# Embedding, recurrent layer and first router in one block, with mixing vectors multiplied into the projection weights

## What was changed

One function `front` with one block takes the place of `embed`, `rwkv` and the first call of `route`. Its TensorE, ScalarE and VectorE streams are written out for all four sequences. It works by half sequences (4 tiles, index `q`) in the embedding and in both layer norms. Sequences 2 and 3 are embedded between the steps of the recurrences of sequences 0 and 1, and the router's normalisation, transposes and logits of sequence b-1 come between the projections of sequences b and b+1. The three mixed inputs are gone: W is multiplied once by the mixing vector and once by one minus it (12 small ScalarE operations), and each projection sums four products, two with the transposed input and two with the same input one token earlier, where it had two. The affine multiplication moves from GpSimd to VectorE; the standardisation, and the router's normalisation, from VectorE to ScalarE. Square roots become Exp of a multiple of Ln. The expert weights are now loaded from the start of `dispatch_top2`.

```diff
-def embed(nc, st, tok_ids, emb, pos, alpha, beta, constants):
-def rwkv(nc, st, decay, bonus, mix_k, mix_v, mix_r, wk, wv, wr, wo):
+def front(nc, st, tok_ids, emb, pos, alpha, beta, constants, decay, bonus, mix_k, mix_v, mix_r, wk, wv, wr, wo, w_router, r_bias, xn_dram):
+        ORDER = [("X", 0, q) for q in range(Q)]
+        for b in range(B):
+            if b < B - 1:
+                ORDER += [("X", b + 1, q) for q in range(Q)]
+            if b > 0:
+                ORDER += [("R", b - 1, q) for q in range(Q)] + [("L", b - 1, 0)]
+        ORDER += [("R", B - 1, q) for q in range(Q)] + [("L", B - 1, 0)]
+        AT = {u: t for t, u in enumerate(ORDER)}
...
         def col(i, c):
             return cols[:, i * C + c:i * C + c + 1]
...
-            def mix_in(s, b):
-                dve.wait_ge(xt_ready, (b + 1) * Q)
-                s.mark(dve.tensor_tensor(dif[:, 0:S], xt_now(0), xt_before(0), ALU.subtract))
-                s.step(dve.tensor_tensor(dif[:, S:2 * S], xt_now(1), xt_before(1), ALU.subtract))
-                need(dve, projected, b * (C * U))
-                for i in range(3):
-                    for c in range(C):
-                        last = dve.scalar_tensor_tensor(out=mixed(i, c), in0=dif[:, c * S:(c + 1) * S], scalar=col(i, c),
-                                                        in1=xt_before(c), op0=ALU.mult, op1=ALU.add)
-                    last.then_inc(mix_ready, 1)
...
         @block.gpsimd
         def _(pool):
+            pool.wait_ge(idx_in, 16)
+            for n in range(NT):
+                pool.indirect_dma_start(out=tile_of(n), out_offset=None, in_=emb,
+                                        in_offset=bass.IndirectOffsetOnAxis(ap=tok_idx[:, n:n + 1], axis=0),
+                                        ).then_inc(rows_in[n // HT], 16)
...
+            def turn(kind, b, q, src, ready):
+                half, c = q // C, q % C
+                pe.wait_ge(ready, 2 * b + half + 1)
+                t = AT[kind, b, q]
+                take_bank(t)
+                for j in range(HT):
+                    n = half * HT + j
+                    last = pe.transpose(bank(t)[:, j * P:(j + 1) * P], src[:, n * D + c * P:n * D + (c + 1) * P], ident[:, :])
+                last.then_inc(t_made, 1)
             def project(b, d):
                 for i in range(3):
-                    if d == 0:
-                        pe.wait_ge(mix_ready, b * 3 + i + 1)
                     for m in range(NC):
                         k = d * U + i * NC + m
+                        if i == 0 and d == 0:
+                            pe.wait_ge(t_read, AT["X", b, (m + 1) * C - 1] + 1)
                         need(pe, kvr_ready, b * (C * U) + k - 1)
-                        for c in range(C):
-                            last = pe.matmul(ps_p[:, (k % 2) * CHUNK:(k % 2 + 1) * CHUNK], weight(i, c, d * P, P),
-                                             mixed(i, c, m * CHUNK, CHUNK), start=(c == 0), stop=(c == C - 1))
+                        terms = [(fold(i, when, c, d * P, P), xt_of(b, c, when, m * CHUNK, CHUNK)) for when in range(2) for c in range(C)]
+                        for x, (lhs, rhs) in enumerate(terms):
+                            last = pe.matmul(ps_p[:, (k % 2) * CHUNK:(k % 2 + 1) * CHUNK], lhs, rhs,
+                                             start=(x == 0), stop=(x == len(terms) - 1))
                         last.then_inc(projected, 1)
             def output(b):
                 pe.wait_ge(gated_ready, (b + 1) * C)
                 for g in range(G):
+                    need(pe, added, (b - 1) * G + g + 1)
                     for j in range(2):
                         n = 2 * g + j
                         for d in range(C):
...
                                              start=(d == 0), stop=(d == C - 1))
                     last.then_inc(out_ready, 1)
+            def route(b):
+                for q in range(Q):
+                    turn("R", b, q, xr, xr_ready)
+                t = AT["L", b, 0]
+                take_bank(t)
+                pe.wait_ge(t_read, t)
+                for n in range(TB):
+                    for c in range(C):
+                        last = pe.matmul(bank(t)[:, n * E:(n + 1) * E], xrt[:, c * S + n * P:c * S + (n + 1) * P],
+                                         router[:, c * E:(c + 1) * E], start=(c == 0), stop=(c == C - 1))
+                last.then_inc(t_made, 1)
+            pe.wait_ge(ident_made, 2)
+            for q in range(Q):
+                turn("X", 0, q, xn, xn_ready)
             pe.wait_ge(w_in, 16 * 9)
+            pe.wait_ge(folds, 3 * 2 * C)
             project(0, 0)
+            for b in range(B):
+                if b > 0:
                     output(b - 1)
                 project(b, 1)
+                if b < B - 1:
+                    for q in range(Q):
+                        turn("X", b + 1, q, xn, xn_ready)
+                if b > 0:
+                    if b == 1:
+                        pe.wait_ge(later_in, 16 * (len(constants) + 2))
+                    route(b - 1)
+                if b < B - 1:
                     project(b + 1, 0)
             output(B - 1)
+            route(B - 1)
...
+            def standardise(q):
+                act.wait_ge(y_scale, q + 1)
+                for n in range(q * HT, (q + 1) * HT):
+                    last = act.activation(tile_of(n), tile_of(n), ACT.Identity, scale=y_rec[:, n:n + 1], bias=y_off[:, n:n + 1])
+                last.then_inc(z_ready, 1)
+            def normalise_router(q):
+                act.wait_ge(r_scale, q + 1)
+                need(act, xr_stored[q % 2], q // 2 * 16)
+                if q >= 2:
+                    act.wait_ge(t_made, AT["R", q // 2 - 1, Q - 1] + 1)
+                for n in range(q * HT, (q + 1) * HT):
+                    at = (n % TB) * D
+                    last = act.activation(xr[:, at:at + D], tile_of(n), ACT.Identity, scale=r_rstd[:, n:n + 1], bias=r_off[:, n:n + 1])
+                last.then_inc(xr_ready, 1)
...
             def take_turned(b):
+                need(act, projected, (b - 1) * (C * U))
                 for q in range(Q):
...
+            root_h = lambda q: inverse_root(q, h_stat, h_mv, h_log, h_logged, h_rstd, h_root)
+            deviation(0)
+            standardise(0)
+            deviation(1)
             act.wait_ge(w_in, 16 * 9)
             act.activation(neg_w[:, :], cols[:, 4 * C:5 * C], ACT.Exp).then_inc(decay_ready, 1)
+            act.wait_ge(rest_ready, 1)
+            root_h(0)
+            standardise(1)
+            normalise(0)
+            for i in FOLDED:
+                for c in range(C):
+                    act.activation(fold(i, 0, c, 0, D), weight(i, c, 0, D), ACT.Copy,
+                                   scale=rest_of_one[:, i * C + c:i * C + c + 1]).then_inc(folds, 1)
+                    act.activation(fold(i, 1, c, 0, D), weight(i, c, 0, D), ACT.Copy, scale=col(i, c)).then_inc(folds, 1)
+            deviation(2)
+            root_h(1)
+            normalise(1)
+            take_turned(0)
+            deviation(3)
+            standardise(2)
+            standardise(3)
+            take_projected(0, 0, 0)
+            take_projected(0, 0, 1)
+            for q in (2, 3):
+                inverse_root(q, h_stat, h_mv, h_log, h_logged, h_rstd, h_root)
+            take_projected(0, 0, 2)
+            for b in range(B):
+                wkv_exps(b, 0)
+                take_projected(b, 1, 0)
+                if b < B - 1:
+                    normalise(2 * b + 2)
+                    normalise(2 * b + 3)
+                take_projected(b, 1, 1)
+                guess_inverse(b, 0)
+                take_projected(b, 1, 2)
+                if b < B - 1:
                     take_turned(b + 1)
+                if b > 0:
+                    for q in (2 * b - 2, 2 * b - 1):
+                        inverse_root(q, r_stat, r_mv, r_log, r_logged, r_rstd, r_root)
+                    for q in (2 * b - 2, 2 * b - 1):
+                        normalise_router(q)
+                    take_routed(b - 1)
+                if b < B - 2:
+                    for q in (2 * b + 4, 2 * b + 5):
+                        deviation(q)
+                wkv_exps(b, 1)
+                if b < B - 2:
+                    for q in (2 * b + 4, 2 * b + 5):
+                        standardise(q)
+                if b < B - 1:
+                    take_projected(b + 1, 0, 0)
+                    take_projected(b + 1, 0, 1)
+                guess_inverse(b, 1)
+                if b < B - 2:
+                    for q in (2 * b + 4, 2 * b + 5):
+                        inverse_root(q, h_stat, h_mv, h_log, h_logged, h_rstd, h_root)
+                if b < B - 1:
+                    take_projected(b + 1, 0, 2)
+            for q in (HQ - 2, HQ - 1):
+                inverse_root(q, r_stat, r_mv, r_log, r_logged, r_rstd, r_root)
+                normalise_router(q)
+            take_routed(B - 1)
...
```

(184 more changed lines are left out.)

308 lines of the change are left out of this document (125 added, 183 removed).

## What the kernel has to compute

```python
y = emb[x] + pos_enc
h = alpha * ((y - mean(y)) / (std(y, ddof=1) + 1e-6) + beta)

def recurrent(x):                       # x = layernorm(h)
    xs = shift_by_one_token(x)          # first token: zeros
    xk = x * time_mix_k + xs * (1.0 - time_mix_k)
    xv = x * time_mix_v + xs * (1.0 - time_mix_v)
    xr = x * time_mix_r + xs * (1.0 - time_mix_r)
    K, V, R = xk @ Wk.T, xv @ Wv.T, xr @ Wr.T
    # per channel, over time, with the running maximum pp:
    #   y   = (exp(pp-p)*aa + exp(U+k-p)*v) / (exp(pp-p)*bb + exp(U+k-p)),  p = max(pp, U+k)
    #   aa  = exp(pp+w-p2)*aa + exp(k-p2)*v;  bb likewise without v;  pp = p2 = max(pp+w, k)
    return (sigmoid(R) * wkv(K, V)) @ Wo.T

h = h + recurrent(layernorm(h))
x = layernorm(h)
logits = x @ Wr_router + br             # then the top 2 of 8 experts, attention, a second mixture
```

## Where the time went without the edit

| | us |
|---|---|
| median of 3 runs | 2047.3 (2045.08 to 2047.36) |
| the profiled execution's own time | 2045.9 |
| its span | 2044.3 |
| busy in the span: PE / DVE / ACT / POOL | 1586.1 / 1321.4 / 957.1 / 406.3 |
| busy from 0 to 72 us (most of the embedding): PE / DVE / ACT | 0.00 / 48.72 / 2.13 |
| busy from 345 to 385 us: PE / DVE / ACT | 12.65 / 30.53 / 8.75 |
| busy from 385 to 422 us: PE / DVE / ACT | 28.05 / 15.78 / 8.46 |

### Its profile

The page is one execution under the profiler, slowest core; times in us unless marked ns, Lnnn a source line. Parts: engine busy times, 40 slices in busy tenths (PEclk is TensorE's granted clock), DMA queues, the critical chain, the costliest instruction groups (busy, mean ns, idle before and its releaser), DMA issues. The chain is left out here.

```text
span 2044.3 us, 30432 instructions
## 1 busy us (share of the span) xinstructions
PE 1586.1 (78%) x8582; PEld 905.4 (44%) x8592; DVE 1321.4 (65%) x2576; ACT 957.1 (47%) x1236; POOL 406.3 (20%) x645
## 2 busy tenths in 40 slices
PE   0056553657999976898999999999999996438992
PEld 0023322657999973452333232332333226428992
DVE  5779989653444435557888787888888816472223
ACT  0144443202444435554777676776777771103440
POOL 7300000002555541001111111111111200003550
PEclk9978676757999998898999999999999998558996
DMA  4000000342222227661222223332222132501225
GB/s 116 21 0 0 0 0 0 103 144 76 70 70 71 69 63 196 143 148 39 51 49 51 51 53 55 64 70 51 50 50 55 67 114 79 197 0 50 72 69 180
DMA packets 88347, 143.45 MB, mean 70 GB/s; under 512 B 19636, under 2 KB 49076, under 8 KB 88052
## 3 DMA queue, kind: packets, MB, share of 16 engines
q1 hardware_dynamic: 71144, 91.79, 18.3%
q0 software_dynamic: 17072, 50.09, 7.9%
HBM read 87.30 MB, written 48.50 MB: 66 GB/s over the span
## 5 line engine op out<-in xcount | busy, mean ns | idle before, releaser
L1864 DVE TENSOR_REDUCE mx<-at_pr 128x2 f32<-128x512 f32 x960 | 607.7, 685 | 96.6 <-PE at_pr L1752 96.3
L1831 ACT ACTIVATE at_ex<-at_pk 128x1024 f32<-128x1024 f32 x512 | 496.4, 1021 | 187.1 <-PE at_pk L1766 183.5
L1752 PE MATMUL at_pr<-at_k,at_q 96*128 96x512 bf16 x960 | 335.1, 389 | 12.6 <-issue 6.7
L1766 PE MATMUL at_pk<-at_q,at_k 108*128 108x512 bf16 x1024 | 306.9, 383 | 0.9 <-ACT at_ex L1831 0.2
L1776 PE MATMUL at_pv<-at_ex,at_v 128*32 128x512 f32 x2048 | 275.7, 610 | 0.6 <-ACT at_ex L1831 0.6
L934 POOL DMA_INDIRECT x_xin<-xn,x_rows_now x112 | 108.3, 967 | 614.5 <-DVE x_rows_now L1012 581.9
L977 PE MATMUL x_ph<-x_xt,x_w_now 128*128 128x128 f32 x1792 | 221.9, 278 | 0.0
L977 PEld LDWEIGHTS x_ph<-x_xt,x_w_now 128*128 128x128 f32 x1792 | 212.8, 195 | 0.1
L986 PE MATMUL x_py<-l_w_sb,x_hidt 128*128 x896 | 211.9, 380 | 0.0
L1752 PEld LDWEIGHTS at_pr<-at_k,at_q 96*128 96x128 bf16 x960 | 95.5, 100 | 259.0 <-DVE mx L1864 157.8
L1065 ACT ACTIVATE x_w_now<-l_w_sb 128x1024 f32 x112 | 118.2, 1057 | 149.2 <-PEq L47 130.3
(11 more groups left out here) (264 smaller groups left out, 1868.1 us busy)
## 6 DMA issues: line engine op xcount, KB each, us to landing
l_w_sb<-in_L_ffn_W SPq DMA_DIRECT2D x32, 512.0 KB, 9.8
qk_groups<-qk_parts SPq DMA_DIRECT2D x32, 384.0 KB, 4.6
at_q<-qk_groups SPq DMA_DIRECT2D x96, 128.0 KB, 4.0
at_k<-qk_groups SPq DMA_DIRECT2D x96, 128.0 KB, 5.8
xn<-g_xn SPq DMA_DIRECT2D x8, 1024.0 KB, 5.0
c_y<-y POOLq DMA_DIRECT2D x16, 512.0 KB, 5.4
contexts<-at_raw POOLq DMA_DIRECT2D x31, 256.0 KB, 3.4
at_v<-v_all SPq DMA_DIRECT2D x16, 272.0 KB, 6.7
```

Source lines behind the costliest of these rows:

```text
L1752: pe.matmul(ps_r[:, r * CHUNK:(r + 1) * CHUNK], qs[u][0:QROWS, j * S + t * P:j * S + (t + 1) * P], ks[u][0:QROWS, j * S + half * CHUNK:j * ...
L1766: last = pe.matmul(ps_k[:, j * CHUNK:(j + 1) * CHUNK], ks[u][:, j * S + kt * P:j * S + (kt + 1) * P], qs[u][:, j * S + half * CHUNK:j * S ...
L1831: act.activation(ex[:, at:at + 2 * CHUNK], ps_k[:, pair * 2 * CHUNK:(pair + 1) * 2 * CHUNK], ACT.Exp).then_inc(exp_done, 1)
L1864: dve.tensor_reduce(mx[:, to:to + 2], ps_r[:, r * CHUNK:(r + 1) * CHUNK] .rearrange("p (k c) -> p k c", c=KEYS), AX_X, ALU.max).then_inc(m ...
```

## A guess before measuring

The prediction took TensorE as the new bound, 63 us a sequence plus some 10 for ScalarE's order; the front ends at 351 against 415.9, so 2047 - 65 = 1982 us, 8 times in 10 between 1950 and 2012.

## Measured

The kernel now needs 3.0% less time.

| | us |
|---|---|
| kernel before, median | 2046.19 (2038.89 to 2047.36, 4 runs) |
| changed kernel, median | 1983.88 (1980.07 to 1987.93, 4 runs) |
| ratio | 0.9703, 95% interval 0.9672 to 0.9734 |
| span of the profiled execution, before / after | 2044.3 / 1986.3 |

The change makes the kernel 3.0% faster, about 62 us; 1982 was forecast. Here the front is cut into three stages in both kernels: up to the first scan, to the last gated output, and to the router's last logits. First the windows view of the kernel before, then that of the changed kernel (start:end, length, busy time of PE, PEld, DVE, ACT, POOL, granted clock, DMA share, GB/s).

The account below looks back on a forecast made before the run.

Parts of the forecast that it names:

- VectorE bounds the recurrence before, at 201.79 of 228 us busy: Recurrent stage of the kernel before: VectorE is the bound, busy 201.79 of 228 us, TensorE 123.28 at granted clock 0.74.
- The recurrence starts once the first sequence is embedded, and the first half-projection ends at 62: Head of the front: recurrence starts once sequence 0 is embedded; first half-projection ends at 62 us.
- The first sequence's output begins at 116, and then come periods of 73: Recurrence: the first sequence's output can begin at 116 us, and two periods of 73 bring 262.
- TensorE becomes the bound: Recurrence after the change: output 10, two half-projections 42, input transposes 4, router 3.5 + 4 make 63 us a sequence.
- ScalarE's order adds some 10 us a sequence: Recurrence: router normalisation and copies precede the second half's exponentials, and TensorE has only two projection banks; some 10 us.
- The router costs 3.5 + 4 us of TensorE a sequence: Router inside the recurrence: takes 3.5 + 4 us of TensorE's 63 us a sequence.
- The front ends at 351, and 415.9 - 351 = 65 come off: End of front: last output, projection, router at 305, exponentials, sums, division 327, output and router 351; against 415.9 saves 65.
- The expert load finishes under dispatch and slots: Behind the front: the expert load, now issued at the front's end, should finish under the dispatch and slot blocks.
- The opposite case, TensorE at its lower level throughout: TensorE holds its lower clock: 250 us takes 500, front ends past 540, total near 2170 us; chance of slower 0.04.

## Looking back

### Why the prediction was right

The main cause is the early start of the recurrence. In the kernel before, four sequences were embedded before the recurrence's block began, and the first scan started at 116.75 us; in the changed kernel only the first sequence is complete and the second is in hand, the other two are embedded between the recurrences, and it starts at 52.56 us. What this uses is VectorE's idle time. A kernel with that alone, mixing on VectorE and the router in a block of its own as before, took 1989.9 us against 2041.2, a ratio of 0.9733 (0.969 to 0.9776): up to the last gated output its VectorE work was nearly that of the kernel before, 291.9 against 295.7 us, and its VectorE idle time 23.0 us against 67.4; the whole change gave 0.9669 (0.963 to 0.9709) beside it and 0.9703 (0.9672 to 0.9734) in another series. So about four fifths of the gain (51.3 of 64.9 us) are the overlap, together with what comes with it in that form: work by half sequences, the standardisation on ScalarE and streams without loops, which no run tried apart.

The Trainium skill, in "Perfetto Trace Analysis", section Optimization Strategy, says that a kernel whose most-contended engine changes over time may gain by interleaving such regimes. The case of the embedding is not quite the page's: VectorE was the busiest engine in it, 75.83 of 116.75 us before the first scan, and in the recurrence, 219.87 of 246.39; interleaving still gained, since it had gaps in both. The router's stage is the page's case, with TensorE the busiest at 40.70 of 52.76 us, and there interleaving lost, as told below.

Step by step:

- **VectorE bounds the recurrence before, at 201.79 of 228 us busy.** True as a share, and it does not say what a trade is worth. With the mixing taken off VectorE and the projections doubled, all else in its old blocks and order, the kernel became 48 us slower (ratio 1.0226, 1.0196 to 1.0255). VectorE's waits for the inverse and for the exponentials were 47.7 and 44.4 us there: ScalarE takes both only behind copies of projection results, and these came every 3.4 us. The Trainium skill, in "Perfetto Trace Analysis", section Identifying the Most-Contended Engine, takes the engine with the highest occupancy as the one to optimise first. Folding alone does relieve that engine in the recurrence, from 219.87 to 191.37 us, and puts 71.3 us on TensorE (123.53 to 194.78), which was the less busy one; the time went up, so here the occupancies did not tell what the trade would give.
- **The recurrence starts once the first sequence is embedded, and the first half-projection ends at 62.** Right: ScalarE's last copy of it starts at 62.42 us.
- **The first sequence's output begins at 116, and then come periods of 73.** The outputs began at 122.61, 197.01 and 269.05, that is 6.6 us later, and then 74.4 and 72.0 us apart. What the sum left small was VectorE's work in the first sequence. The forecast had 54 us for it, from 62 to 116. From the first exponentials at 64.07 to the end of that sequence's recurrence at 122.55 it took 58.5 us, in which VectorE was idle for only 1.71; some 16 us of it are the embedding of the third sequence. The periods agree with the forecast, but the first of them partly by luck, as the next step shows.
- **TensorE becomes the bound.** Half right, and its number came out by luck where it was wrong. The forecast adds up TensorE's work, 63 us a sequence, and has no sum of VectorE's. TensorE measured 63.62 and 66.64 us in the two periods. But in the first, in which the fourth sequence is embedded, VectorE had 68.06 of 74.40 us, and with two of the four products left out the period was still 72.72; only the second, with VectorE at 52.66 us, shrank to 63.13. In all, TensorE's busy time in the recurrence fell by 70.1 us with half the products and the stretch by 17.8 (279.41 to 261.63), the kernel to 1963 us.
- **ScalarE's order adds some 10 us a sequence.** The size is right for two sequences: VectorE waited 9.50 and 9.77 us for the exponentials of the second half in the third and fourth, and 0.37 us in the second, right behind 2.68 us for another result of ScalarE. The reason is right in part: in each of the two waits the router's normalisation and copies stand first in ScalarE's order, and 7.15 us of it ScalarE itself waited for the logits on TensorE.
- **The router costs 3.5 + 4 us of TensorE a sequence.** Mis-sized: its transposes took 3.9 us of TensorE, but each batch of logits 6.97 us at a granted clock of 0.50. With the router taken out to its old block the recurrence was 38.9 us shorter and the tail 25.5 us longer, and the kernel took 1970.1 us, ratio 0.9643 (0.9619 to 0.9666). So the router's place in the block gained nothing and cost 9.0 us by the start of dispatch (366.85 against 357.83).
- **The front ends at 351, and 415.9 - 351 = 65 come off.** It ended at 359.22, so 56.7 us came off there and 58.0 in the spans; the medians differ by 62.3. The total was right to 2 us of 1984, which is partly luck: the front was forecast 8.2 us too early. The second period ended 7.1 us late, nearly all of it from the first sequence; the last sequence's recurrence took that back to 5.0 (331.97 against 327), and its output and router made it 8.2, about 3 us of it the slow logits. Against that, the wait from the last logits to the start of dispatch fell from 12.44 to 7.63 us, which no step forecast, and the difference that is left is within the scatter of the unchanged part behind, which took between 1601.9 and 1619.5 us in the traces.
- **The expert load finishes under dispatch and slots.** Right: its last DMA is issued at 378.13 us and the first of the experts' block at 412.94; the first expert transpose waited 11.16 us for its rows, against 11.36 before, and the first matmul with an expert's weights, at 423.65, waited for none.
- **The opposite case, TensorE at its lower level throughout.** It did not come: the granted clock in the recurrence rose from 0.72 to 0.86, and to 1.00 in the middle of a projection (135 to 145 us). With half the products it was 0.73, so the rise came with the doubled projections. The logits did run at the lower level throughout, as told above.

What folding is worth (no mixing on VectorE, four products for each projection where there were two) depends on the rest. In the old blocks it cost 48 us. In the one-block form without the router it took the kernel from 0.9733 (0.969 to 0.9776) to 0.9643 (0.9619 to 0.9666), some 21 us by the start of dispatch (379.23 to 357.83), 6.9 of them before the first scan. There VectorE had been busy 251.07 of the 255.97 us of the recurrence, and folding brought it to 222.45 of 240.49. With the router inside, mixing back on VectorE gave 0.9712 (0.9672 to 0.9751) beside 0.9669 (0.963 to 0.9709) for the changed kernel: the intervals overlap, and the traces have 4.6 us between them (371.41 against 366.85). In that form, by the start of dispatch, the mixing on VectorE cost 22.6 us and the doubled products 18.0, each beside the kernel with half the products and no mixing (348.85). That the new ScalarE order of the one-block form is what lets folding pay is argued from the waits (44.4 us for exponentials in the old order, 25.1 us in the new with the router and 6.3 without); no run changed that order by itself.

### What to carry to other kernels

Where a stage leaves the next one's busiest engine idle, it can pay to start the next one into it: with that alone the head before the first scan shrank by 58 us (116.75 to 58.98) and the recurrence, with half of the embedding inside, grew by 10 (246.39 to 255.97). Work moved off the busiest engine need not gain: look at what else gets longer, and at what stands behind it in the fixed order of the engines that feed the busiest one. Folding alone, with VectorE's busy time down from 1321.4 to 1284.0 us in the whole span, made this kernel 48 us slower. Add up each engine's work for each period, not only that of the engine expected to bind: here VectorE had 68.06 of 74.40 us in one period and TensorE 66.64 of 72.04 in the next. And test each part of a large change alone: the fastest kernel here that computes the same function is not the whole change but the one without its router part (1970.1 us).

### What the runs showed of the hardware

A batch of the router's logits, 32 matmul records with 8 columns each, ran at either clock level (1.2 or 2.4 GHz; 0.50 or near 1.00 in the profile), and with the router inside the block always at the lower one. Windows view of such batches, kernel before (its first, and the third and the fourth, which follow each other without a gap) and changed kernel:

```profile
391.30:394.80 3.50, 3.50 (x34) 3.50 (x33) 3.20 (x11) 2.15 (x5) 0.00 (x0) 0.97 0.16 49
405.20:408.50 3.30, 3.30 (x32) 3.30 (x30) 0.00 (x0) 0.71 (x2) 0.00 (x0) 0.97 0.96 310
408.50:412.00 3.50, 3.50 (x18) 3.50 (x18) 0.00 (x0) 0.00 (x0) 0.00 (x0) 0.50 1.08 375
```

```profile
161.60:168.30 6.70, 6.70 (x32) 6.70 (x33) 4.91 (x4) 0.00 (x0) 0.00 (x0) 0.50 0.00 0
239.00:245.70 6.70, 6.70 (x32) 6.70 (x32) 0.00 (x0) 0.00 (x0) 0.00 (x0) 0.50 0.01 2
```

A batch is busy for the whole window in both, so it is not the gaps inside it. In the changed kernel each came behind transposes of the router at 0.50, ahead of which TensorE had waited 3.5 us and more for ScalarE, and it stayed there to its end; the projections behind it also began at 0.50 (168.40 to 171.00). In the kernel before, the first two batches were granted 0.97 and 0.94 although the transposes just ahead of them ran at 0.51 and 0.53, and between the third and the fourth the clock fell from 0.97 to 0.50 with no gap in the busy time. With folding alone, in the same old block, all four batches ran at 0.50. What decides between the two is not settled by these runs; the price is about 3 us a batch, 6.97 us against 3.77.
